# A graph-network kernel: the first layer norm, a degree sum, two small products and a value row rearranged

### Which function is being tuned?

```python
h = (x @ W).reshape(n, heads, out_c)                 # first graph attention, 8 heads of 96
al_s = jnp.einsum('nhc,hc->nh', h, a_src)            # "logits", with al_d the same
...
probs = jax.nn.softmax(xs @ Wg, axis=-1)             # mixture of 8 experts, the best 2 of each token
topv, topi = jax.lax.top_k(probs, K)
cw = topv / jnp.sum(topv, axis=-1, keepdims=True)
... cw[e] * (relu(x @ W1[e] + b1[e]) @ W2[e] + b2[e])
...
deg = jax.ops.segment_sum(ew, col, num_segments=n) + 1.0      # second graph part
...
kv_sum = sum over the tokens of l2norm(k) * v        # second mixing part: one row of 768
y = layernorm(l2norm(q) * kv_sum)
```

### Which lines change?

The loop of the first layer norm takes the statistics of tile i+1 ahead of the normalization of tile i, and ScalarE takes two square roots per step ahead of its evictions. The spill of WA is issued as soon as WA is complete, ahead of the load of W2; its ten tiles are added on DVE between the logits of tiles 1 to 4 instead of on POOL. A product and a reduction in folding W2 become one instruction. The expert weights are made per tile inside the aggregation loop, b2 is loaded ahead of that loop, and transposes and bias products follow in two halves; DVE drains the bias products ahead of the tables for the experts' biases and slots. The value row is summed by DVE (key norm applied while vv is emptied), and TensorE only sums the one tile over its rows, after the second tile of vq. Left out of the diff below: the order of the packets, and the places of four small buffers.

```diff
                 send(key)
-            sp.wait_ge(ev("ln_xn"), NT)
-            load(w2f, A["L0_gnn_W2"].rearrange("(k p) n -> p k n", p=P), "w2f")
             sp.wait_ge(ev("adj_all"), 1)
             sp.dma_start(A["spill_w"][0:120], WA[0:120]).then_inc(ev("spill"), 16)
             sp.dma_start(A["spill_w"][120:TILE], WA[120:TILE]).then_inc(ev("spill"), 16)
+            sp.wait_ge(ev("ln_xn"), NT)
+            load(w2f, A["L0_gnn_W2"].rearrange("(k p) n -> p k n", p=P), "w2f")
             sp.wait_ge(ev("deg_sum"), 1)
...
             load(wg, A["L0_ffn_Wg"].rearrange("(k p) e -> p k e", p=P), "wg")
+            load(b2m, A["L0_ffn_b2"], "b2m")
             sp.wait_ge(packet_ready, packets["agg2", NT - 1] + 1)
-
-            load(b2m, A["L0_ffn_b2"], "b2m")
             def expert(t):
...
                 pool.dma_start(row, src.partition_broadcast(P)).then_inc(ev(name), 16)
-            pool.wait_ge(ev("spill"), 32)
-            for lo, n in ((5, 5), (3, 2), (2, 1), (1, 1)):
-                ins = pool.tensor_tensor(WA[:, 0:n, :], WA[:, 0:n, :], WA[:, lo:lo + n, :], ALU.add)
-                if lo > 1:
-                    own.step(ins)
-                    own.settle()
-            ins.then_inc(ev("deg_sum"), 1)
             emptied(pool, "alT", 1)
...
             ready(pe.matmul(slot(g)[:, 0:EXP], ones, chosen[:, NT - 1, :], start=False, stop=True))
-            pe.wait_ge(ev("cw_in"), 1)
+            pe.wait_ge(ev("b2m"), 16)
             for q in range(2):
+                pe.wait_ge(ev("cw_in"), 5 * q + 5)
                 g = take_slot("cwT", q)
                 for i in range(5):
                     o = 512 * (i // 3) + TILE * (i % 3)
                     mm = pe.transpose(slot(g)[0:EXP, o:o + TILE], cw[:, 5 * q + i, :], ident[0:TILE, 0:TILE])
                 ready(mm)
-            pe.wait_ge(ev("b2m"), 16)
-            for i in range(NT):
-                if i % 5 == 0:
-                    emptied(pe, "cwT", i // 5)
-                g = take_slot("bo", i)
-                for b in range(2):
-                    mm = pe.matmul(slot(g)[0:TILE, 512 * b:512 * b + HALF], cwT[:, i * TILE:i * TILE + TILE],
-                                   b2m[:, b * HALF:b * HALF + HALF], start=True, stop=True)
-                ready(mm)
+                emptied(pe, "cwT", q)
+                for i in range(5 * q, 5 * q + 5):
+                    g = take_slot("bo", i)
+                    for b in range(2):
+                        mm = pe.matmul(slot(g)[0:TILE, 512 * b:512 * b + HALF], cwT[:, i * TILE:i * TILE + TILE],
+                                       b2m[:, b * HALF:b * HALF + HALF], start=True, stop=True)
+                    ready(mm)
             def turned(t):
...
                 token_tile("vv", i, xT, vWv[0], vWv[1])
-            pe.wait_ge(ev("kv_in"), 1)
-            for i in range(NT):
-                emptied(pe, "vv", i)
-            g = take_slot("vkv")
-            for b in range(2):
-                for i in range(NT):
-                    mm = pe.matmul(slot(g)[0:TILE, 512 * b:512 * b + HALF], rk[:, i:i + 1].broadcast_to([TILE, TILE]),
-                                   vK[:, i, b * HALF:b * HALF + HALF], start=(i == 0), stop=(i == NT - 1))
-            ready(mm)
             a, b = weights("vWq", 0), weights("vWq", 1)
             for i in range(NT):
                 token_tile("vq", i, xT, a, b)
+                if i == 1:
+                    pe.wait_ge(ev("kv_in"), 1)
+                    g = take_slot("vkv")
+                    for half in range(2):
+                        mm = pe.matmul(slot(g)[0:TILE, 512 * half:512 * half + HALF], ones[:, 0:TILE],
+                                       kvsum[:, half * HALF:half * HALF + HALF], start=True, stop=True)
+                    ready(mm)
                 if i >= 2:
...
             root_of(0)
-            turned_tile("xn", 0, xT)
-            for i in range(NT):
+            root_of(1)
+            for i in range(NT):
+                if 2 * i + 2 < NT:
+                    root_of(2 * i + 2)
+                    root_of(2 * i + 3)
+                if i == 0:
+                    turned_tile("xn", 0, xT)
                 if i + 1 < NT:
-                    root_of(i + 1)
                     turned_tile("xn", i + 1, xT)
...
             act.activation(rk, rk, ACT.Sqrt).then_inc(ev("l2"), 1)
-            g = take(act, "vkv")
-            leave(g, kvrow.rearrange("p (b n) -> p b n", b=2), banks(g, HALF)[0:TILE])
-            for i in range(NT):
+
+            def query_norm(i):
                 g = take(act, "vq", i)
                 act.wait_ge(ev("q_norm"), i)
                 squared(g, rq, i).then_inc(ev("q_norm"), 1)
+
+            query_norm(0)
+            query_norm(1)
+            g = take(act, "vkv")
+            leave(g, kvrow.rearrange("p (b n) -> p b n", b=2), banks(g, HALF)[0:TILE])
+            for i in range(NT):
+                if i >= 2:
+                    query_norm(i)
                 root_of(i)
...
             dve.wait_ge(ev("x"), 32)
-            for i in range(NT):
-                normal("xn", i, statistics(i, acc), acc, H)
+            counted = [statistics(0, acc)]
+            for i in range(NT):
+                if i + 1 < NT:
+                    counted.append(statistics(i + 1, acc))
+                normal("xn", i, counted[i], acc, H)
             exps = [0]
...
                 logits(i)
+                if 1 <= i < 5:
+                    if i == 1:
+                        dve.wait_ge(ev("spill"), 32)
+                    lo, n = ((5, 5), (3, 2), (2, 1), (1, 1))[i - 1]
+                    ins = dve.tensor_tensor(WA[:, 0:n, :], WA[:, 0:n, :], WA[:, lo:lo + n, :], ALU.add)
+                    if i < 4:
+                        chain(ins)
+                    else:
+                        ins.then_inc(ev("deg_sum"), 1)
             slopes(HEADS)
...
                 for w in range(2):
-                    chain(dve.tensor_tensor(prod2, w2f[:, k, :], a2row[:, w, :], ALU.mult))
-                    ins = dve.tensor_reduce(Wa2[:, k, w:w + 1], prod2, AXX, ALU.add)
+                    ins = dve.tensor_tensor_reduce(out=prod2, in0=w2f[:, k, :], in1=a2row[:, w, :], scale=1.0, scalar=0.0,
+                                                   op0=ALU.mult, op1=ALU.add, accum_out=Wa2[:, k, w:w + 1])
                     if k == KT - 1 and w == 1:
...
                 chain(dve.tensor_tensor(seen[:, i + 1, :], seen[:, i, :], chosen[:, i, :], ALU.add))
+            def weigh_choice(i):
+
+                dve.wait_ge(ev("chosen"), i + 1)
+                chain(dve.tensor_tensor(cw[:, i, :], chosen[:, i, :], pr[:, i, :], ALU.mult))
+                chain(dve.tensor_reduce(csum[:, i:i + 1], cw[:, i, :], AXX, ALU.add))
+                chain(dve.reciprocal(csum[:, i:i + 1], csum[:, i:i + 1]))
+                dve.tensor_scalar(cw[:, i, :], cw[:, i, :], csum[:, i:i + 1], None, ALU.mult).then_inc(ev("cw_in"), 1)
+
             def slots(i):
...
                     gate(j - 1)
+                    weigh_choice(j - 1)
                 g = take(dve, "agg2", j)
...
             dve.tensor_copy(rowi, rowf).then_inc(ev("map"), 1)
-            chain(dve.scalar_tensor_tensor(out=cw, in0=rank, scalar=1.5, in1=pr, op0=ALU.is_lt, op1=ALU.mult))
-            chain(dve.tensor_reduce(rsum, cw, AXX, ALU.add))
-            chain(dve.reciprocal(rsum, rsum))
-            dve.tensor_tensor(cw, cw, rsum.unsqueeze(2).broadcast_to([TILE, NT, EXP]), ALU.mult).then_inc(ev("cw_in"), 1)
-            dve.wait_ge(ev("cw_in"), 1)
+            weigh_choice(NT - 1)
+            for i in range(NT):
+                g = take(dve, "bo", i)
+                give(dve.tensor_tensor(two(acc[:, i, :]), banks(g, HALF)[0:TILE], two(acc[:, i, :]), ALU.add), g)
             dve.wait_ge(ev("cols"), 16 * 7)
...
             dve.tensor_copy(rz, dinv).then_inc(ev("b1t"), 1)
+            dve.wait_ge(ev("cw_in"), NT)
             for k in range(2):
                 chain(dve.scalar_tensor_tensor(out=ptmp, in0=rank, scalar=float(k), in1=cw, op0=ALU.is_equal,
                                                op1=ALU.mult))
                 chain(dve.tensor_reduce(share[:, k, :], ptmp, AXX, ALU.add))
-            for i in range(NT):
-                g = take(dve, "bo", i)
-                give(dve.tensor_tensor(two(acc[:, i, :]), banks(g, HALF)[0:TILE], two(acc[:, i, :]), ALU.add), g)
             for n in range(NTAU):
...
                 add_packet(i, "co", i, scalar=dinv[:, i:i + 1])
+            dve.wait_ge(ev("l2"), 1)
+            chain(dve.tensor_scalar(rk, rk, 1e-12, None, ALU.max))
+            chain(dve.reciprocal(rk, rk))
             for i in range(NT):
                 g = take(dve, "vv", i)
                 if i == 0:
                     for n in range(NT):
                         emptied(dve, "vk", n)
-                give(dve.tensor_tensor(two(vK[:, i, :]), banks(g, HALF)[0:TILE], two(vK[:, i, :]), ALU.mult), g)
-            dve.wait_ge(ev("l2"), 1)
```

(39 more changed lines are left out.)

### Where does the old version spend its time?

How to read it: one execution, slowest core, us unless ns; L and a number is a source line. 1 busy time by engine, 2 the same in 40 slices (tenths; PEclk the granted TensorE clock), 3 DMA queues, 4 the chain that set the end, 5 groups by cost and what they waited for, 6 DMA issues and landing times.

```text
span 2979.9 us, 31067 instructions
## 1 busy us (share of the span) xinstructions
PE 2729.0 (92%) x11881; PEld 1889.5 (63%) x11881; DVE 1482.0 (50%) x2251; ACT 965.4 (32%) x1579; POOL 126.2 (4%) x146
## 2 busy tenths in 40 slices
PE   6998649999989899989985999999799999899999
PEld 5785335678986556667863865556577777455555
DVE  7994549979993364431116120133476776322220
ACT  7893100068871142212211202022344443322210
POOL 1000030000000001100012000000000000000000
PEclk9999969999999899969996999999899999899999
DMA  9800341021103301179965320000201100300000
GB/s 243 301 0 1 105 113 60 27 85 51 50 4 68 72 23 32 54 245 360 358 237 144 68 67 17 16 1 15 71 29 35 36 29 16 116 6 11 11 11 11
DMA packets 131740, 238.13 MB, mean 80 GB/s; under 512 B 18639, under 2 KB 99572, under 8 KB 131118
## 3 DMA queue, kind: packets, MB, share of 16 engines
q1 hardware_dynamic: 116418, 192.97, 21.2%
q0 software_dynamic: 15200, 43.44, 4.4%
HBM read 173.10 MB, written 63.25 MB: 79 GB/s over the span
## 4 chain that ended last, share of the span: by engine, by line
PE 80%; DVE 11%; DMA 4%; issue 2%; ACT 2%; POOL 1%; DVEq 1%; SPq 0%; ACTq 0%; POOLq 0%
PE ps L930 22%; PE ps L1322 14%; PE ps L1306 14%; PE ps L884 5%; PE ps L1130 4%; PE ps L1179 4%; PE ps L1190 4%; PE ps L947 3%; DVE arena L1890 3%; DVE arena L1891 2%; PE ps L1243 1%; DMA spill_w<-arena 1%; PE ps L1040 1%; PE ps L1232 1%; DMA arena<-in_x_dram 1%
## 5 line engine op out<-in xcount | busy, mean ns | idle before, releaser
L930 PE MATMUL ps<-arena 128*125 128x384 f32 x2160 | 716.7, 492 | 10.3 <-issue 5.9
L930 PEld LDWEIGHTS ps<-arena 128*125 128x125 f32 x2160 | 407.4, 190 | 296.5 <-issue 22.5
L1322 PE MATMUL ps<-arena 128*125 128x384 f32 x1280 | 416.1, 489 | 14.4 <-DVE arena L2273 14.4
L1306 PE MATMUL ps<-arena 128*128 128x312 f32 (+1 forms) x1536 | 407.1, 427 | 15.0 <-DVE arena L2273 15.0
L1306 PEld LDWEIGHTS ps<-arena 128*128 128x128 f32 x1536 | 292.1, 190 | 129.8 <-issue 16.8
L1322 PEld LDWEIGHTS ps<-arena 128*125 128x125 f32 x1280 | 241.7, 189 | 188.7 <-issue 17.6
L1334 ACT ACTIVATE arena<-ps 128x750 f32<-128x750 f32 (+5 forms) x140 | 109.1, 780 | 669.6 <-PE ps L930 208.5
L2273 DVE SCALAR_TENSOR_TENSOR arena<-arena 128x1250 f32<-128x1250 f32 (+1 forms) x170 | 231.4, 1383 | 114.3 <-PE ps L1306 110.8
L884 PE MATMUL ps<-arena 128*125 128x380 bf16 x1280 | 212.5, 327 | 9.9 <-DVE arena L1722 9.9
L1826 DVE SCALAR_TENSOR_TENSOR arena<-ps,arena 125x768 f32<-125x768 f32 x30 | 28.7, 956 | 355.3 <-PE ps L1322 293.5
L884 PEld LDWEIGHTS ps<-arena 128*125 128x125 bf16 x1280 | 172.7, 137 | 49.5 <-DVE arena L1722 12.6
(11 more groups left out here) (309 smaller groups left out, 2664.5 us busy)
## 6 DMA issues: line engine op xcount, KB each, us to landing
arena<-in_L_ffn_W_dram SPq DMA_DIRECT2D x54, 1152.0 KB, 8.1
xs_rows<-arena SPq DMA_DIRECT2D x1, 30720.0 KB, 99.6
arena<-in_kw_dram SPq DMA_DIRECT2D x24, 512.0 KB, 4.7
arena<-al_dst POOLq DMA_DIRECT2D x18, 625.0 KB, 4.8
arena<-xs_rows SPq DMA_DIRECT2D x27, 384.0 KB, 7.7
y_rows<-arena POOLq DMA_DIRECT2D x27, 384.0 KB, 6.7
arena<-in_kw_dram SPq DMA_DIRECT2D x6, 1536.0 KB, 10.1
arena<-in_x_dram SPq DMA_DIRECT2D x2, 3600.0 KB
```

The source lines that it names most:

```text
L930: mm = pe.matmul(slot(g)[0:TILE, 512 * half:512 * half + HALF], xt[:, k, i * TILE:i * TILE + TILE], w[:, k, :], start=(k == 0), stop=(k == ...
L1306: mm = pe.matmul(slot(g)[:, 512 * b:512 * b + wd_], w[:, r % 2, ORDER[p], o * P:o * P + P], feat[place(f)][:, lo + b * wd_:lo + b * wd_ + ...
L1322: mm = pe.matmul(slot(g)[0:TILE, 512 * b:512 * b + HALF], fv[:, q, :], w2c[m][q][:, b * HALF:b * HALF + HALF], start=(p == 0 and q == 0), ...
```

### What were the times without the change?

| what | before |
|---|---|
| timed executions: median (lowest to highest) | 2983.23 us (2977.67 to 2984.29) |
| the profiled execution: its own time, span | 2981.63 us, 2979.9 us |
| busy PE, DVE, ScalarE (ACT), GpSimd (POOL) | 2729.0, 1482.0, 965.4, 126.2 us |
| chain that ended last, by engine | PE 80%, DVE 11%, DMA 4%, issue 2%, ACT 2%, POOL 1% |
| 246 to 344 us (first layer norm, h1): PE busy, granted clock | 74.98 us, 0.93 |
| 344 to 411 us (end of h1, logits, spill, degree sums): PE busy, granted clock | 15.13 us, 0.63 |
| degree sums on POOL, four additions | 385.82 to 411.03 us |
| DVE's logits of one tile: two products (0.95 us each), two reductions (1.81 us together) | 3.7 us a tile, 342.66 to 379.7 us |
| DVE empties the 30 packets of "neg" (L1911) | 9.28 us |
| one DVE sum of 125x1250 f32 (L1890) | 1.45 us |
| bias product L1160, 40 matmuls, from 1279.71 us | 25.96 us |

### What was expected?

TensorE was taken to bound the kernel, so its waits count. Savings of 17.5, 51.5, 3.5 and 13 us sum to 85.5 us, taking 2983.2 to 2897.7 us; predicted 2898 us, range 2884 to 2914 us.

### What happened to the run time?

Faster: a run takes 2.9% less time than it did.

The changed kernel takes 2894.03 us (four runs, 2891.13 to 2897.41), the kernel before 2981.06 us beside it (2977.67 to 2984.29). The ratio is 0.971, with a 95% interval of 0.9697 to 0.9722: 87 us less.

What follows compares the result with a forecast made beforehand.

Steps and rivals of the forecast that it cites:

- First layer norm: In h1: tiles follow each other every 8.4 us instead of 10.5, so ten tiles end near 341.5 instead of 359: 17.5 us.
- Issuing the spill first and adding its tiles on VectorE: Between h1 and mk: spill and sums fit in while h1 still runs, saving 51.5 us more.
- The engine of the sums: Degree sums before mk: about 13 us on DVE against 25 us on POOL, fitting between the logits during h1.
- The spill over by 290 us: Spill of WA: issued near 248 us, it is over by about 290 us, while h1 is still running.
- 9.3 us in which VectorE empties "neg" behind the last logits: Between h1 and mk: 9.3 us of DVE emptying "neg" remain, besides 3.7 us of logits and 1.5 us of hand-offs.
- mk near 356 us: Start of mk: near 356 us instead of 424.9 us.
- A faster folding of W2 gives nothing: Folding of W2: making it faster gains nothing, because TensorE is the later one there.
- Expert weights made earlier, in two halves, 3.5 us: Before the experts: TensorE's 6 us wait shrinks, less about 1 us for a second hand-off and some loop cost: 3.5 us.
- Value row summed on VectorE, 13 us: Value row: 13.2 us of matmuls and a 1.4 us wait become four matmuls of 1.3 us, saving 13 us.
- The strongest way to the other side: h1 and mk: TensorE without rests at half clock costs 94 us more, giving 2992 us; slower by over 0.2%: chance 0.02.

### Why was the prediction right in its sum and wrong in its split?

The forecast was 2898 us (2884 to 2914), and 2894.03 us was measured. The sum held because the start of mk was forecast from what still stands behind h1 once both parts are in place; how that gain divides between the parts was forecast wrongly. The main cause of the measured gain is the order of ScalarE in the first layer norm. With ScalarE's old order put back alone the kernel took 2939.35 us, ratio 0.9864 to the kernel before (0.9847 to 0.988), against 0.971 (0.9697 to 0.9722) for the whole change: about half of the 87 us hangs on taking the roots ahead of the evictions of h1.

- *First layer norm, 17.5 us by a rhythm of 8.4 instead of 10.5 us a tile of h1, as the roots no longer wait for evictions.* The mechanism was right. In the trace the tiles follow each other every 8.39 us, and h1's last tile is evicted from 341.0 us instead of 359.2. ScalarE's order alone had held it back: without the roots ahead the kernel took 2939.35 us, and undoing VectorE's new order (statistics one tile ahead) as well left 2940.16 us; undoing VectorE's order alone gave 2896.87 us.
- *Issuing the spill first and adding its tiles on VectorE, 51.5 us.* This is the step that failed, not in the sum but in what it was ascribed to. With the spill late and the sums on GpSimd, and only the layer norm in its new order, the kernel took 2909.69 us: undoing spill and sums costs 16 us. With the old layer norm, and spill and sums as changed, it took 2940.16 us: undoing the layer norm costs 46 us. I had counted for the layer norm only what it saves TensorE in h1, and overlooked two things that stand behind its end: VectorE's logits (with the old order the first of them begins at 343.6 us, as soon as the tenth tile is normalized), and the spill, which waited for the tenth normalized tile. The layer norm ending at 285.6 instead of 342.7 us moves both the logits (37 us for ten tiles) and even the late spill to where h1 hides them. In the traces the new layer norm alone moves the start of mk, the product behind "neg", by 53.8 us, spill and sums alone by 22.0, both together by 70.3 (69 were forecast). The two gains overlap by 5.5 us, so the split depends on the order a little: 48 to 54 us for the layer norm, 17 to 22 for spill and sums. In neither order is it 17.5 and 51.5.
- *The engine of the sums.* The forecast set 13 us on VectorE against 25 on GpSimd; the four additions took 12.6 us. But with the spill first, the sums on GpSimd gave 2892.26 us, the same. Where they run does not matter once they hide behind h1.
- *The spill over by 290 us:* with the spill first and the sums on GpSimd it released them at 288.7 us. *9.3 us in which VectorE empties "neg" behind the last logits:* 9.04 us. *mk near 356 us:* 354.61.
- *A faster folding of W2 gives nothing:* as forecast. VectorE waited 13.9 us for the first query's exponentials before and 17.5 us after; TensorE, with the query and the transposes for the shifts, is the later one. This is read from the two traces; the folding was not undone alone.
- *Expert weights made earlier, in two halves, 3.5 us:* 3.7 us between the start of the second aggregation and the first expert, read from the two traces; this part was not undone alone. The aggregation's tiles still follow each other every 15.3 us, so the extra work on VectorE in that loop cost it nothing.
- *Value row summed on VectorE, 13 us:* 13.0 us in the traces, and with it back on TensorE the kernel took 2907.94 us, 13.9 more.
- *The strongest way to the other side, TensorE at half its clock in h1 and mk without its rests:* it did not come. The granted clock was 0.95 from 247 to 341 us and 0.98 from 355 to 528 us.

The two profiled executions differ by 90.5 us, 5 more than the forecast sum of 85.5. About 3 of these 5 us lie between mk and the second aggregation, where the change only makes the folding of W2 shorter. 2.8 of them are one tile: the first product behind the reload of x took 10.78 us before and 7.98 after. The view of stretches around it, for the kernel before and then for the changed one (length, busy time of PE, PEld, DVE, ACT, POOL, granted clock, DMA share, GB/s):

```profile
922.00:933.00 11.00, 10.74 (x26) 6.02 (x27) 3.28 (x5) 0.00 (x0) 0.00 (x0) 0.73 0.05 15
```

```profile
851.50:859.50 8.00, 7.97 (x26) 4.71 (x27) 3.04 (x4) 0.00 (x0) 0.00 (x0) 1.00 0.05 17
```

TensorE had stood idle for 3.30 us ahead of that tile before and for 2.41 us after. The mean granted clock was 0.73 in the first, so part of it ran at the lower of the two levels, and 1.00 in the second. The change does not touch that tile or the work just before it. In the kernels with one part undone, the same tile took from 7.98 us (behind 2.99 us of idle time) to 11.01 us (behind 2.78 us). So these 2.8 us are not put down to the change.

### What carries over to other kernels?

Before costing a shortened stage, list what its last instruction releases: an engine that works in order, or a queue with a wait at its head, can move a whole later stage. Where a small operation (a root of 125 numbers) stands behind a large one's eviction on the same engine, look for a ring through the other engines: here putting roots of 0.2 us each ahead of the evictions was worth some 45 us. Undo the parts one by one and in pairs, because the gains of two changes that hide the same wait need not add up: here 53.8 and 22.0 us alone made 70.3 us together.

### What did the hardware show?

A product of two SBUF operands on VectorE was held while GpSimd added: with the spill first and the sums on GpSimd, a logits product of 0.95 us took 12.78 us. It began 1.8 us into the first addition, and two products ended at 303.25 and 309.51 us (290.47 + 12.78, 303.17 + 6.34), while GpSimd's first two additions took 13.71 and 6.18 us in a kernel with the same collision. By these lengths, an estimate, the additions ended near 302.4 and 308.7 us, 0.8 us before the products did. So each product seems to have run only when an addition was over. The two reductions at 309.55 us kept to their 1.81 us although GpSimd was still adding, until 315.85.

"SBUF — State Buffer" of the Trainium skill, section "Who interferes with whom", says that a VectorE instruction with two inputs in SBUF contends with a GpSimd instruction that reads SBUF, that the first to issue keeps the shared port for its whole instruction, and that a reduction does not contend. The trace agrees: 12.78 us for the product, 1.81 us for the two reductions. In the kernel before, the additions ran from 385.82 us on, when VectorE had nothing to do, so they took 25.2 us and not 27.15, and no product was held.

The degrees' 20 matmuls took 4.36 us in the kernel with the spill late, behind an idle time of 15.39 us, at a granted clock of 0.50 (1.2 GHz), and 2.24 us in the changed kernel, right behind h1, where it was 1.00 (2.4 GHz): here the stage that no longer waited was also computed faster.
